# Constant products in the waits of TensorE, a first V tile with its waits apart, and a norm that reads the low halves directly

**Trace summary.** The page is one execution under the profiler, slowest core; times in us unless marked ns, Lnnn a source line. Parts: engine busy times, 40 slices in busy tenths (PEclk is TensorE's granted clock), DMA queues, the critical chain, the costliest instruction groups (busy, mean ns, idle before and its releaser), DMA issues.

```text
span 387.6 us, 5137 instructions; the slowest of 8 cores (380.9 to 387.6 us)
## 1 busy us (share of the span) xinstructions
PE 363.3 (94%) x1679; PEld 296.8 (77%) x1679; DVE 257.6 (66%) x468; ACT 210.0 (54%) x386; POOL 213.8 (55%) x268
## 2 busy tenths in 40 slices
PE   5998799999899999999999999998999899999993
PEld 4785687787688787787787787786698688888882
DVE  5378766775685776776775785785568969453434
ACT  3347654764564665565664664652768535445431
POOL 2673849857539539538639539436013357645631
PEclk9588899999999999999999999999999999999998
DMA  5403415605713902803802803504002184655201
GB/s 157 108 3 93 120 56 148 145 20 179 224 46 94 235 12 50 260 4 55 257 2 87 224 3 79 193 2 122 2 0 83 44 258 150 199 168 136 96 0 54
DMA packets 17498, 40.37 MB, mean 104 GB/s; under 512 B 2528, under 2 KB 3264, under 8 KB 17472
## 3 DMA queue, kind: packets, MB, share of 16 engines
q1 hardware_dynamic: 17472, 40.05, 36.1%
HBM read 39.40 MB, written 0.64 MB: 103 GB/s over the span
## 4 chain that ended last, share of the span: by engine, by line
PE 53%; DVE 18%; ACT 14%; DMA 5%; issue 4%; POOL 4%; SPq 1%; DVEq 0%; POOLq 0%
PE ring_ps L133 12%; PE ring_ps L135 11%; PE ring_ps L134 11%; PE acc_ps L133 5%; PE acc_ps L134 4%; PE acc_ps L135 4%; ACT scratch L894 3%; DMA scratch<-gates 2%; DVE one_ps L1278 2%; ACT scratch L911 2%; ACT scratch L915 2%; POOL w_lo L1521 2%; ACT ring_ps L929 2%; DVE h_lo L1318 2%; ACT y_hi L921 2%
## 5 line engine op out<-in xcount | busy, mean ns | idle before, releaser
L1521 POOL TENSOR_TENSOR w_lo<-w_raw,w_hi 128x512 fp32r<-128x512 f32 (+2 forms) x65 | 89.0, 1373 | 37.3 <-ACT w_hi L843 33.8
L133 PE MATMUL ring_ps<-xn_hi,w_hi 128*128 128x512 f32 (+1 forms) x208 | 82.4, 396 | 4.9 <-DVE h_lo L1318 4.8
L135 PE MATMUL ring_ps<-xn_hi,w_lo 128*128 128x512 f32 (+1 forms) x208 | 80.8, 389 | 0.0
L134 PE MATMUL ring_ps<-xn_lo,w_hi 128*128 128x512 f32 (+1 forms) x208 | 80.8, 388 | 0.0
L133 PEld LDWEIGHTS ring_ps<-xn_hi,w_hi 128*128 128x128 f32 x208 | 39.5, 190 | 15.3 <-DVE h_lo L1318 8.1
L904 ACT ACTIVATE a_hi<-ring_ps 128x512 fp32r<-128x512 f32 (+2 forms) x48 | 25.2, 525 | 45.0 <-DVE ring_ps L1267 44.9
L135 PEld LDWEIGHTS ring_ps<-xn_hi,w_lo 128*128 128x128 f32 x208 | 39.4, 189 | 8.4
L134 PEld LDWEIGHTS ring_ps<-xn_lo,w_hi 128*128 128x128 f32 x208 | 39.5, 190 | 6.6
L1604 POOL TENSOR_TENSOR scratch<-scratch 128x512 f32<-128x512 f32 x16 | 21.8, 1361 | 28.2 <-ACT scratch L935 25.9
L1509 POOL CAST w_hi<-w_raw 128x512 fp32r<-128x512 f32 (+1 forms) x43 | 27.9, 649 | 15.6 <-DMA w_raw<-in_w_e 7.6
L1267 DVE TENSOR_TENSOR ring_ps<-ring_ps,scratch 128x512 f32<-128x512 f32 (+2 forms) x48 | 27.6, 604 | 13.2 <-PE ring_ps L135 13.2
(11 more groups left out here) (243 smaller groups left out, 860.8 us busy)
## 6 DMA issues: line engine op xcount, KB each, us to landing
scratch<-gates SPq DMA_DIRECT2D x24, 512.0 KB, 5.7
w_raw<-in_w_e SPq DMA_DIRECT2D x34, 256.0 KB, 4.3
w_raw<-in_w_e SPq DMA_DIRECT2D x20, 384.0 KB, 3.3
w_raw<-in_w_qk SPq DMA_DIRECT2D x8, 384.0 KB, 5.2
wc_raw<-in_w_c SPq DMA_DIRECT2D x8, 256.0 KB, 3.6
scratch<-g_rows SPq DMA_DIRECT2D x7, 256.0 KB, 6.3
w_raw<-in_w_v SPq DMA_DIRECT2D x4, 256.0 KB, 4.1
w_raw<-in_w_mix SPq DMA_DIRECT2D x3, 256.0 KB, 4.0
```

Of the source, the lines that this page charges most:

```text
L133: pe.matmul(out, w_hi, x_hi, start=first, stop=False)
L134: pe.matmul(out, w_hi, x_lo, start=False, stop=False)
L135: return pe.matmul(out, w_lo, x_hi, start=False, stop=last)
L1521: ins = pool.tensor_tensor(w_lo[:, p % W_SLOTS, there], w_raw[:, p % RAW_SLOTS, there], w_hi[:, p % W_SLOTS, there].bitcast(F32), ALU.subt ...
```

**Old kernel.**

| what | value |
|---|---|
| time, median of 3 runs | 389.42 us (389.13 to 389.43) |
| profiled execution, own time | 389.35 us |
| its span, slowest core (core 0) | 387.6 us |
| spans of the 8 cores, 0 to 7 | 387.6, 385.2, 381.5, 386.4, 386.0, 380.9, 384.0, 386.7 us |
| mean granted TensorE clock of the 8 cores | 0.969, 0.981, 0.991, 0.979, 0.981, 0.994, 0.982, 0.981 |
| TensorE busy | 363.3 us (94%) |
| VectorE, ScalarE, GpSimd busy | 257.6, 210.0, 213.8 us |
| chain that ended last | TensorE 53%, VectorE 18%, ScalarE 14%, DMA 5% |

**Task.**

```python
xn = layernorm(x)
q, k, v, g = xn @ Wq, xn @ Wk, xn @ Wv, xn @ Wg
log_g = log_sigmoid(6.906768 + g)
logG  = cumsum(log_g, axis=1)
a     = (q @ k.T * scale) ** 2
a     = where(causal, a * exp(logG[t] - logG[s]), 0)
norm  = sum(a, axis=-1) + 1e-06
y     = (a @ v) / norm
out   = y @ Wc + bc
```

**Patch.**

`WARM_UP` goes from 10 to 13 products. Constant products, which nobody reads, are added after the second token tile's transposes (3), after all transposes (2), ahead of the decay sums (3), after head 0's second score product and second V tile of part 1 (6), and before and after the transposition of the gates (2 each). They write to a corner of `acc_ps`, later to `norm_ps`. The first V tile takes its six products in another order: high by high for both halves of the contraction, then high by low with the wait for each piece's low weights, then low by high with the wait for the low tokens. In head 0 the norm multiplies ones with the four chunks of `a_lo`, and GpSimd makes no sums for that head.

```diff
-WARM_UP, WARM_NORM = 10, 14
+WARM_UP, WARM_TOKENS, WARM_VALUES, WARM_SUMS, WARM_SCORES, WARM_TURN, WARM_NORM = 13, 3, 2, 3, 6, 2, 14
...
-            def keep_warm(n):
+            def keep_warm(n, to=acc_ps[:, 1, T - P:T]):
                 for _ in range(n):
-                    pe.matmul(acc_ps[:, 1, 0:P], upto[:, :], upto[:, :], start=True, stop=True)
+                    pe.matmul(to, upto[:, :], upto[:, :], start=True, stop=True)
+            def keep_warm_norm(n):
+                pe.wait_ge(decay_raw, TT)
+                keep_warm(n, norm_ps[:, 0:P])
...
                     mm.then_inc(tok_turned, 1)
+                    if t == TT // 2 - 1:
+                        keep_warm(WARM_TOKENS)
...
+            def first_values(bank, tok):
+                pe.wait_ge(xn_hi_ready, 1)
+                pe.wait_ge(w_hi_ready, KC)
+                for k in range(KC):
+                    pe.matmul(bank, xn_hi[:, k, tok], w(w_hi, "v", k, 0, VHALF), start=(k == 0), stop=False)
+                for k in range(KC):
+                    wait_w(pe, "v", k)
+                    pe.matmul(bank, xn_hi[:, k, tok], w(w_lo, "v", k, 0, VHALF), start=False, stop=False)
+                pe.wait_ge(xn_ready, 1)
+                for k in range(KC):
+                    mm = pe.matmul(bank, xn_lo[:, k, tok], w(w_hi, "v", k, 0, VHALF), start=False, stop=(k == KC - 1))
+                return mm
...
                 for t in tiles:
-                    pe.wait_ge(xn_ready, t * P // TH + 1)
...
+                    if n == 0:
+                        mm = first_values(bank, tok)
+                    else:
+                        pe.wait_ge(xn_ready, t * P // TH + 1)
...
+                if h == 0:
+                    for j, (_, width) in enumerate(CHUNKS):
+                        at = A_AT[j, q]
+                        mm = pe.matmul(norm_ps[:, T - width:T], ones_r[:, :], a_lo[:, at:at + width], start=False, stop=(j == TT - 1))
+                    mm.then_inc(summed, 1)
+                    return
                 pe.matmul(norm_ps[:, 0:P], ones_r[:, :], a_lo[:, A_AT[0, q]:A_AT[0, q] + P], start=False, stop=False)
-                pe.wait_ge(low_summed, i + 1)
+                pe.wait_ge(low_summed, i - REP + 1)
...
             turn_tokens()
+            keep_warm(WARM_VALUES)
             values(0, [0])
...
             values(0, [3])
+            pe.wait_ge(log_out, 1)
+            keep_warm(WARM_SUMS)
             decay_sums()
...
                     values(1, [1])
+                    keep_warm_norm(WARM_SCORES)
...
                     values(1, [3])
+                    keep_warm_norm(WARM_TURN)
                     wait_bank("turn", 0)
                     turn_gates(0, weight0, bank("turn", 0))
+                    keep_warm_norm(WARM_TURN)
...
-                low_sum0(h)
-                low_sum1(h)
+                if h:
+                    low_sum0(h)
+                    low_sum1(h)
```

More of the change, by code:

```diff
@@ L560, in values @@
                     after(pe, v_copied if part else v_ready, t - 1)
[L561 to L565, removed]
+                    tok = slice(t * P, (t + 1) * P)
+                    if n == 0:
+                        mm = first_values(bank, tok)
+                    else:
+                        pe.wait_ge(xn_ready, t * P // TH + 1)
+                        for k in range(KC):
+                            wait_w(pe, "v", part * KC + k)
+                            mm = product3(pe, bank, xn_hi[:, k, tok], xn_lo[:, k, tok], w(w_hi, "v", part * KC + k, 0, VHALF),
+                                          w(w_lo, "v", part * KC + k, 0, VHALF), k == 0, k == KC - 1)
                     mm.then_inc(v_proj, 1)
```

**Outcome.** The kernel now needs 0.65% less time.

The changed kernel took 387.65 us, the median of 13 runs, against 389.46 us for the kernel before, also 13 runs, timed beside it. The ratio is 0.9935 with a 95% interval of 0.9913 to 0.9958: the change makes the kernel faster by 0.65%, or 2.5 us by the ratio (the two medians lie 1.8 us apart). Forecast were 7.1 us, so a quarter to a third of them came, and the time lies outside the forecast range of 379.8 to 386.0 us. (One execution of 422.57 us, in which four cores were slow together, is in the median and not in the ratio.)

A forecast was written before the change was run, and what follows sets the result against it. TensorE, through its granted clock, was taken to bound the opening and head 0. Slowest core: 387.6 - 6.5 - 1.5 + 1.0 = 380.6 us, plus 1.75 us outside the span: 382.3 us, range 379.8 to 386.0 us.

The forecast's parts named there:

- I expect every core then to keep the clock through the opening: Opening: filled waits let every core keep TensorE's clock, as core 5 does; minus 6.5 us on core 0.
- strongest way to the other side: Opening: one core still loses the clock, nothing of 6.5 us shows, additions cost; about 390.3 us; slower by over 0.2%: 0.03.
- The size of 6.5 us for the opening: Opening, core 0: core 5's 6.7 us earlier end read as nearly all the half clock's price; minus 6.5 us.
- 1.5 us for head 0: Head 0: the sum's term for keeping the clock after the 1.85 and 1.28 us waits, given as 1 to 2 us.
- the 8.0 us that stood in the sum ahead of its costs: Slowest core: the sum's gains, 6.5 us and 1.5 us, before 1.0 us of costs.
- the head 0 terms: Head 0: 1.5 us in the sum for the kept clock, part of the gain taken back by VectorE's chain.
- Keeping the clock there is worth about 1 to 2 us more: Head 0, after the 1.85 us wait at 35.5 us and 1.28 us wait for GpSimd's sum: 1 to 2 us gained.
- The costs: Constant products outlasting their waits delay the transposes or the gates, up to 0.5 us each, about 1 us in all.

The follow-up runs named there:

- the head 0 part alone: Changed kernel with ten start products, none in the opening's other waits, V tile in old order; head 0's changes kept: 388.51 us, 0.999 to the kernel before.

**Why the direction was right and the size wrong.**

- **What gained the time.** The main cause is the granted clock in the opening. Before, core 0 had 0.50 from 15 to 20 us; after, 1.00, and the sums of log gates that end its opening start at 23.64 us instead of 27.58. With the opening part alone (the constant products around the token transposes and the V tile's new order) the kernel took 385.75 us (ratio 0.9913, interval 0.9893 to 0.9933), with those products alone 387.19 us (0.9955, 0.9931 to 0.9978), and with the head 0 part alone 388.51 us (0.999, 0.9973 to 1.0008). The forecast named this cause.

- **The step that failed: "I expect every core then to keep the clock through the opening".** The slowest of eight counts, and 10 of 96 core spans of the changed kernel still had a mean clock under 0.99. Those ten average 386.0 us, and the 60 spans with 0.995 or more average 381.3 us. Seven of the twelve comparable executions held at least one such core, and took 387.9 us on average; the five without took 385.8 us. A mean clock doesn't say where it was lost. In the profiled execution the only core under 0.99 was core 4, which fell in the opening; two cores that fell later, at 40 us, had 0.995 and 0.994. Core 4 waited 0.45 us for the high tokens and 1.16 us for low weights, fell to 0.50 and ended at 386.3 us. The fall in the opening is about half of that delay: core 4 is 3.5 us behind core 7 (379.9 us) at the sums of log gates, loses 1.7 us more up to the second norm of head 0, with a clock of 0.82 to 0.83 from 40 to 50 us, and 1.2 us at a late transfer of gates at 98 us. With four more products in the wait for low weights no core was left under 0.99 (0 of 48), and the kernel took 385.69 us (ratio 0.9911, 0.9892 to 0.9929), an interval that overlaps that of the whole change. The forecast had the one core that falls as its strongest way to the other side, with a time of 390.3 us. That was too high: the core that fell did so at about 12.6 us, where core 0 had fallen at about 8.5, and its sums started at 26.7 us, not at 27.6.

- **The size of 6.5 us for the opening was too large, and part of it was counted twice.** The forecast read the 6.7 us between core 0 and core 5 of the kernel before as nearly all the price of the half clock. By the starts of the same products on both cores, core 5 leads by 4.3 us at the sums of log gates. Core 0 makes up 0.8 us to the first norm of head 0 and then loses 2.0 us between the two norms, which start at 44.36 and 53.46 us; there it waits 1.28 us for GpSimd's sum. It loses another 1.3 us up to head 2, where the gates' transfer lands late. The 2.0 us are what the forecast added once more as 1.5 us for head 0. The change gave core 0 back 3.9 us in the opening and 2.0 us between those norms, left the late transfer (a wait of 1.59 us before, 1.73 us after), and lost 0.6 us behind the last norm of the first layer: 5.0 us of the 8.0 us that stood in the sum ahead of its costs.

- **One core was taken as the level for eight.** The sum brought the slowest core to 381.1 us ahead of the head 0 terms, close to the 380.9 us that core 5 reached before. That is near the mean of the cores with an undisturbed clock after the change (381.3 us), but the slowest of eight cores ended at 384.1 us on average even in the executions without a core under 0.99. One part of that spread is named: with the gates' transfer late, cores needed up to 1.7 us longer from head 1 to head 2, and with the load of x moved away all eight were in step there. Moving it brought only 0.3 us, from 385.69 to 385.40 us, which is within the intervals, and a core waited 1.84 us for gates behind the moved load. What makes up the rest is open; a late drop of the clock on one core was seen.

- **"Keeping the clock there is worth about 1 to 2 us more" (head 0).** Nothing of it can be measured in the time, by the 388.51 us of the head 0 part alone. The 2.0 us that core 0 gained between its norms are not a gain of that part: with the opening part alone, GpSimd's sums kept, the two norms of core 0 lie 7.1 us apart just as with the whole change. With the opening part alone seven of eight cores lost their clock in head 0, between 30 and 45 us, and the kernel was no slower for it (385.75 us against 387.65 us). From the sums of log gates to the second norm the eight cores need 24.4 us on average with the whole change and 24.9 us with the opening part alone, so about 0.5 us, against constants that cost something too. One reason is VectorE: on the core read it is busy for 4.90 of the 5 us up to 40 us and computes the routing weights for which TensorE waits, whatever its clock is. Another is that two products don't fill that wait. The two cores that fell to 0.66 behind it needed 25.6 and 26.2 us for the stretch, and the five that kept 1.00 in it 23.7 to 24.5 us. How much of that is the clock and how much the longer wait before it, no run separates.

- **The costs** were forecast at 1 us in all. On core 0 of the changed kernel the transposes start right behind the 13 products, at 7.45 us where they had started at 7.41. The sums of log gates begin at 23.2 to 24.2 us on seven cores, against 23.3 us on the one that kept its clock before, so 0 to 0.9 us were paid; the products between the transposes left idle time of 0.33 us and less in front of the second half.

The Trainium skill, in "TensorE: Matmul & The Clock Gate", section "What's actually happening", says that TensorE's clock is throttled by default and that activity releases it. The traces here agree: core 0's clock fell from 1.00 to 0.50 around the waits of 1.31 and 0.66 us, and filled waits keep it at 1.00. What decides over a single core isn't shown: cores 4 and 7 of one execution stood the same 1.16 us and only core 4 fell, and core 1 stood 0.79 and 0.85 us, as much in all as core 4's 0.45 and 1.16 us, and kept 1.00.

**What to carry to other kernels.**

Where products that nobody reads hold TensorE's clock, count how many cores still lose it, over many executions: the slowest core pays for the rarest miss, and the mean span (382.3 us here, against 384.6 us in executions of the kernel before) shows the gain that the slowest one hides. Split the distance between a good and a bad core by stages before it becomes a term of a sum: here 4.3 of 6.7 us lay in the opening, and the rest had other causes. Look which engine sets the pace of a stretch before you fill its waits; in head 0 VectorE was the busy one, and the fills there brought nothing that could be measured. Don't take the best core of a trace as the forecast for the slowest of eight: what each core loses on its own, here up to 1.7 us for one late transfer, adds to its end.

**What the runs showed of the hardware.**

Small operations of VectorE stretched while GpSimd was at work. These are VectorE's and then GpSimd's lines of core 0 of the changed kernel, in the wait for the gates:

```profile
34.77 0.29 DVE L1251 TENSOR_TENSOR rt_masked<-rt_masked,rt_epick 128x128 f32<-128x128 f32 x1
35.10 0.73 DVE L1252 TENSOR_SCALAR rt_masked<-rt_masked 128x128 f32<-128x128 f32 x1
35.87 1.95 DVE L1253 TENSOR_TENSOR rt_epick<-rt_epick,rt_masked 128x128 f32<-128x128 f32 x1
```

```profile
33.30 1.29 POOL L1557 TENSOR_TENSOR w_lo<-w_raw,w_hi 128x512 fp32r<-128x512 f32 x1
34.93 0.82 POOL L1545 CAST w_hi<-w_raw 128x768 fp32r<-128x768 f32 x1 [0.34 <-DMA w_raw<-in_w_qk]
35.84 1.83 POOL L1557 TENSOR_TENSOR w_lo<-w_raw,w_hi 128x768 fp32r<-128x768 f32 x1
```

The same product of two 128x128 tiles takes 0.29 us when it starts in the gap between two of GpSimd's operations, and 1.95 us when it starts with one of 1.83 us; it ends 0.15 us behind that one. The operation of line 1252 took 0.23 us in such a gap on core 7, and 1.82 to 1.83 us on cores 3, 5 and 6, where it started with GpSimd's long one. The Trainium skill, in "GPSIMD Engine Reference", section "Specifications", says that GpSimd's access to SBUF is shared with VectorE, and that VectorE's instructions with two SBUF inputs or in a 2-port mode contend for it. The lines with two inputs (1251 and 1253) agree, but no run here took GpSimd's operation away to show it.

A wait of one length did and did not cost the clock: 1.16 us of idle time left it at 1.00 on core 7 of the changed kernel and came before a fall on core 4, in the same execution. With the opening part alone, one core fell behind a single wait of 1.16 us, and another kept 1.00 through 0.76 and 1.15 us.
